# 128-row operands and unused matmuls in the first block, and attention score buffers freed by halves

## The edit

The transposed 16 numbers (`qT`) and the weight (`w1T`) become tiles of 128 rows, whose rows 16 to 127 are set to zero once; VectorE clears `w1T` before its load starts, GpSimd clears `qT`. TensorE issues bf16 matmuls of 512 columns into a spare PSUM bank that nothing reads: six before each turn of `q`, one before each of the last two matmuls of the first layer. In the attention VectorE counts two for each unit, one after each half, and TensorE waits for each half of a score buffer by itself; for tile-0 units VectorE still counts both halves at once.

```diff
-        qT = sb("qT", [NQ, CT * P])
+        qT = sb("qT", [P, CT * P])
...
+        idle_bank = bank("idle_bank", [P, CT * P])
...
             nc.gpsimd.memset(runs_q[:, :], 0.0)
+            nc.gpsimd.memset(qT[:, :], 0.0)
             nc.gpsimd.memset(begins_q[:, :], 0.0).then_inc(blank_runs, 1)
...
             def q_turned(c):
                 act.wait_ge(qT_psum, c + 1)
-                nc.scalar.copy(qT[:, :], qT_bank[0:NQ, :]).then_inc(qT_sbuf, 1)
+                if c == 0:
+                    act.wait_ge(blank_runs, 1)
+                nc.scalar.copy(qT[0:NQ, :], qT_bank[0:NQ, :]).then_inc(qT_sbuf, 1)
...
+            def keep_busy(n):
+
+                for _ in range(n):
+                    nc.tensor.matmul(idle_bank[:, :].rearrange("p (k n) -> p k n", k=CT), const["ident16"][:, :],
+                                     const["ident16"][:, :].unsqueeze(1).broadcast_to((P, CT, P)), start=True, stop=True)
+
             def turn_q(c):
+                keep_busy(6)
                 pe.wait_ge(q_ready, c + 1)
...
                 for f in range(NFC):
+                    if f >= 2:
+                        keep_busy(1)
                     if c * NFC + f >= 2:
                         pe.wait_ge(h_sbuf, c * NFC + f - 1)
...
-                if not first(g, 2):
-                    pe.wait_ge(weighted_done, g - 1)
-                elif u == 1:
+                if first(g, 2) and u == 1:
                     pe.wait_ge(places["v_sbuf"], NCH)
                 if tile == 0:
                     for k in range(heads):
+                        if k % (heads // 2) == 0 and not first(g, 2):
+                            pe.wait_ge(weighted_done, g * 2 + (2 * k // heads - 3))
...
                     own = out[:, half * 512:(half + 1) * 512].rearrange("p (h k) -> p h k", h=per)
-
+                    if not first(g, 2):
+                        pe.wait_ge(weighted_done, g * 2 + (half - 3))
...
-                        in1=near_table[:, head:head + heads, :], op0=ALU.max, op1=ALU.mult).then_inc(weighted_done, 1)
-                    dve.wait_ge(weighted_done, g + 1)
+                        in1=near_table[:, head:head + heads, :], op0=ALU.max, op1=ALU.mult).then_inc(weighted_done, 2)
+                    dve.wait_ge(weighted_done, g * 2 + 2)
...
-                last.then_inc(weighted_done, 1)
+                    if k % (heads // 2) == heads // 2 - 1:
+                        last.then_inc(weighted_done, 1)
...
-                    pool.wait_ge(weighted_done, g + 1)
+                    pool.wait_ge(weighted_done, g * 2 + 2)
...
-            w1T=sb("w1T", [NQ, FFN]), w2T=sb("w2T", [P, NFC, C]), b1=sb("b1", [P, NFC]))
+            w1T=sb("w1T", [P, FFN]), w2T=sb("w2T", [P, NFC, C]), b1=sb("b1", [P, NFC]))
...
+            sp.wait_ge(w1_blank, 1)
+            small = [(const["w1T"][0:NQ, :], ins["L0_attn_a_w1"]),
...
         def _(dve):
+            nc.vector.memset(const["w1T"][:, :], 0.0).then_inc(w1_blank, 1)
             nc.vector.memset(blank[:, 0:2 * C], 0.0)
```

More of the change, by code:

```diff
@@ L1465, in setup @@
         pool_made = stack.enter_context(nc.semaphore("pool_made"))
+        w1_blank = stack.enter_context(nc.semaphore("w1_blank"))
         block = stack.enter_context(nc.Block())
@@ L1477, in _ @@
         def _(sp):
-            small = [(const["w1T"][:, :], ins["L0_attn_a_w1"]),
+            sp.wait_ge(w1_blank, 1)
+            small = [(const["w1T"][0:NQ, :], ins["L0_attn_a_w1"]),
                      (const["w2T"][:, :, :], ins["L0_attn_a_w2"].rearrange("(f p) c -> p f c", p=P)),
```

## The program it belongs to

```python
x = x + attn_a(layernorm(x), ...)      # the first block
x = x + ffn(layernorm(x), ...)         # 8 experts, top 1
x = x + attn_b(layernorm(x), ...)      # the attention
x = x + ffn(layernorm(x), ...)

def attn_a(x, ...):                    # the first block
    attn_out = cumprod(cos(x by heads of 8))
    x1 = layer_norm(x + attn_out, gamma1, beta1)
    q = cumprod(cos(x1[..., :16]))                       # 16 numbers per token
    h = einsum('btq,fq->btf', q, w1) + b1                # 16 -> 512: the FFN's first layer
    ffn_out = einsum('btf,cf->btc', relu(h), w2) + b2    # 512 -> 128
    return layer_norm(x1 + ffn_out, gamma2, beta2)

def attn_b(x, ...):                    # 16 heads of 8, 256 positions, causal
    scores = relu(q @ k.T) * R_hat     # R_hat: a table by head and distance
    attn = softmax(where(causal, -inf, scores) / sqrt(8))
    return (attn @ v) @ Wo + bo
```

## Baseline

| | |
|---|---|
| Time, median of 3 runs | 782.79 us (780.35 to 785.07) |
| Time of the profiled execution | 781.54 us |
| Its span on the core | 779.6 us |
| Busy: TensorE matmuls, weight loads | 550.6 us (71%), 461.2 us (59%) |
| Busy: VectorE, ScalarE, GpSimd | 474.3 us (61%), 381.4 us (49%), 486.8 us (62%) |
| Mean granted TensorE clock | 0.842 of full speed |
| L357, first layer of the FFN, 64 records of 16x512 fp32 | 49.7 us, mean 933 ns |
| L366, second layer, 256 records of 128x128 fp32 | 48.7 us, mean 371 ns |

### One profiled run, no edit

How to read it: one execution, slowest core, us unless ns; L and a number is a source line. 1 busy time by engine, 2 the same in 40 slices (tenths; PEclk the granted TensorE clock), 3 DMA queues, 4 the chain that set the end, 5 groups by cost and what they waited for, 6 DMA issues and landing times. The chain is left out here.

```text
span 779.6 us, 17067 instructions
## 1 busy us (share of the span) xinstructions
PE 550.6 (71%) x5170; PEld 461.2 (59%) x5171; DVE 474.3 (61%) x1724; ACT 381.4 (49%) x693; POOL 486.8 (62%) x497
## 2 busy tenths in 40 slices
PE   0089899940009999376899999999998830079993
PEld 0046555630009999254688888888886820079992
DVE  0468888428914444487688888787884960034451
ACT  1367777534032323066687888878785210022230
POOL 3548776323764556656787878878785617735663
PEclk9997766565559999699799999999999855579997
DMA  9992000000232332448423233232300002333320
GB/s 242 288 292 79 0 2 1 0 0 27 101 109 87 97 92 76 110 133 262 128 80 119 77 106 99 89 112 79 109 27 2 1 0 102 108 94 92 99 87 8
DMA packets 58276, 70.50 MB, mean 90 GB/s; under 512 B 6485, under 2 KB 50778, under 8 KB 55936
## 3 DMA queue, kind: packets, MB, share of 16 engines
q1 hardware_dynamic: 48448, 55.33, 24.7%
q0 software_dynamic: 5568, 12.63, 4.7%
q10 hardware_dynamic: 4224, 2.10, 1.0%
HBM read 38.50 MB, written 30.09 MB: 88 GB/s over the span
## 5 line engine op out<-in xcount | busy, mean ns | idle before, releaser
L1204 POOL TENSOR_TENSOR t_weighted<-t_weighted,t_top 128x1024 f32<-128x1024 f32 x96 | 180.5, 1894 | 40.4 <-DVE t_top L1163 25.6
L637 ACT ACTIVATE e_hidT<-e_hid_bank 128x512 f32<-128x512 f32 x78 | 46.6, 597 | 175.0 <-PE e_hid_bank L719 175.0
L1224 ACT ACTIVATE t_probs<-t_turned 128x512 f32<-128x512 f32 x192 | 104.2, 598 | 10.8 <-PE t_turned L1098 10.8
L1098 PE MATMUL t_turned<-ident,t_weighted 128*128 128x128 f32 x768 | 103.2, 278 | 2.6 <-ACT t_probs L1224 2.6
L711 PE MATMUL e_xT_bank<-ident,e_xt 128*128 128x128 f32 x78 | 22.8, 292 | 105.3 <-DMA e_xt<-slots 102.9
L541 POOL DMA_INDIRECT slots<-routed,slot x64 | 63.6, 994 | 51.5 <-DVE slot L496 32.6
L1171 DVE CUSTOM_DVE_ANT_0 t_weighted<-t_score,table 128x256 f32<-128x256 f32 x256 | 92.8, 421 | 4.5 <-PE t_turned L1098 4.4
L1098 PEld LDWEIGHTS t_turned<-ident,t_weighted 128*128 128x128 f32 x768 | 86.6, 143 | 6.2 <-issue 4.0
L719 PE MATMUL e_hid_bank<-e_xT,e_up_w 128*128 128x128 f32 x624 | 87.1, 284 | 0.1
L729 PE MATMUL e_y_bank<-w,e_hidT 128*128 x624 | 82.7, 276 | 0.2
L719 PEld LDWEIGHTS e_hid_bank<-e_xT,e_up_w 128*128 128x128 f32 x624 | 78.4, 197 | 2.3 <-issue 0.5
(11 more groups left out here) (197 smaller groups left out, 1122.0 us busy)
## 6 DMA issues: line engine op xcount, KB each, us to landing
slots<-blank SPq DMA_DIRECT2D x2, 5011.5 KB, 32.7
e_xt<-slots SPq DMA_DIRECT2D x78, 128.5 KB, 2.1
qs<-query_parts SPq DMA_DIRECT2D x48, 192.0 KB
ks<-key_parts SPq DMA_DIRECT2D x48, 192.0 KB
query_parts<-p_split_q SPq DMA_DIRECT2D x16, 192.0 KB, 2.8
key_parts<-p_split_k SPq DMA_DIRECT2D x16, 192.0 KB, 3.6
values<-v_ones SPq DMA_DIRECT2D x16, 144.0 KB, 2.1
x<-in_L_attn_a_x ACTq DMA_DIRECT2D x8, 256.0 KB, 7.9
```

The source lines that it names most:

```text
L1098: last = nc.tensor.transpose(turned_bank[half][:, j * P:(j + 1) * P], weighted[u % W][:, (half * 4 + j) * P:(half * 4 + j + 1) * P], const ...
L1204: nc.gpsimd.tensor_tensor(view, view, tops[u % W][:, 0:heads].unsqueeze(2).broadcast_to((P, heads, (tile + 1) * P)), ALU.subtract).then_in ...
L1224: nc.scalar.activation(probs[u % 4][:, half * 512:(half + 1) * 512], turned_bank[half][:, :], ACT.Exp).then_inc(exped, 1)
```

## A guess before measuring

First-block steps were bound by a VectorE, ScalarE and GpSimd ring, its end by TensorE, the attention's busiest engine. 782.8 - 3 - 4 + 0.5 - 6 gave about 770; with 2 us for ring effects, 772 us, range 762 to 783.

## On the chip

The kernel now needs 1.0% less time.

The kernel takes 773.25 us (median of 4 runs, 770.71 to 776.85) against 782.68 us before on the same chip: a ratio of 0.990, with a 95% interval of 0.987 to 0.993. The profiled execution has a span of 771.0 us.

The account below looks back on a forecast made before the run.

Parts of the forecast that it names:

- The two layers' matmuls: First block, L357 and L366: a clock staying high for most of the block roughly halves both.
- The clock: First block: 16 rows do not hold 2.4 GHz; 128 rows with dummies in the waits keep it high.
- The block's end: End of first block: TensorE is the path, VectorE waits 4.1 us for L366's last bank; about 4 us gained.
- The steps: First block's steps of about 16 us: 3 us gained of ScalarE's 6.0 us wait for the hidden layer's banks.
- a ring of VectorE, ScalarE and GpSimd: First block: work of these three engines sets the step of about 16 us; little of TensorE's gain lies there.
- The attention: Attention score matmuls: waits of 8.4 and 1.9 us for VectorE; waiting by halves gains 6 us.
- The memsets and the allowance: New memsets near the start cost 0.5 us; 2 us more allowed for ring effects.
- The rival: First block: clock stays at 1.2 GHz, eight dummies add about 2 us in each of seven steps; about 791 us; slower 0.10.

## Looking back

### Why the prediction was right, and which of its terms were not

The forecast was 772 us, and the measured time is 773.25 us. It was a sum of five terms: gains of 3 us in the first block's steps, 4 us at that block's end and 6 us in the attention, a cost of 0.5 us and an allowance of 2 us. Two of the gains were counted too large, and a loss was not foreseen; the allowance and small differences elsewhere made up for most of that. So the total is nearer than its terms, and that is in part luck.

**The main cause.** The first block's gain comes from its end, where VectorE waits for TensorE's last matmuls and these now run at the higher clock: from VectorE's last running product of angles to the routing, 27.96 us instead of 32.19. The attention's gain comes from freeing the score buffers by halves: 204.78 us instead of 208.99. With the first block's part restricted to the last of the eight chunks the kernel took 776.13 us against 780.82 (-0.57%); with the attention's part alone it took 777.44 us against 779.80 (-0.42%). Together that is the measured 1.0%.

**The two layers' matmuls (direction right, size too large).** The forecast expected TensorE's matmuls of the first block's two layers to take about half their time. The first layer's 64 records fell from 49.7 to 38.5 us, the second layer's 256 from 48.7 to 33.2 us. The granted clock had been 0.71 from 67 to 144 us, not 0.50 throughout, so less than a factor of two was left.

**The clock (right).** The forecast read from the trace that matmuls of 16 rows do not hold 2.4 GHz, and expected 128 rows with unused matmuls in the waits to do so. From 67 to 144 us the granted clock rose from 0.71 to 0.93. Neither half of this was enough alone. With 16 rows and the unused matmuls the clock was 0.72 and the kernel took 788.74 us against 779.80. With 128 rows and no unused matmuls it was 0.78, and the kernel took 779.87 us against 779.80, no change.

**The block's end (right).** The forecast took 4 us from VectorE's wait of 4.1 us for the last bank of the second layer. That wait fell to 0.7 us, and the stretch from the last product of angles to the routing is 4.2 us shorter.

**The steps (wrong).** The forecast called the step a ring of VectorE, ScalarE and GpSimd, and yet counted 3 us of ScalarE's 6.0 us of waits for TensorE as a gain. Those waits did fall, to 2.5 us, but the seven steps took 107.54 us where they had taken 107.69. Two things were missed. Of the 6.0 us, read from 60 to 165 us, 3.1 us lay behind the last product of angles, at the block's end, for which the 4 us were counted already. And within the seven steps ScalarE's wait for the hidden layer fell by 1.1 us, while its waits for the turned angles and for GpSimd's norm factors grew by 0.6 and 0.5 us; its waits for other engines came to 30.4 us both before and after. With 128 rows and unused matmuls in all chunks but the last the clock was 0.92 from 67 to 144 us, and the kernel took 781.67 us against 780.82 (ratio 1.0013, 0.9991 to 1.0034): nothing gained, and at most 0.7 us by the interval. The 3 us should have been near 0.

**The attention (mechanism right, size too large).** The forecast counted 6 us of 10.3 us of waits. The halves alone shortened the attention from 208.99 to 204.77 us between its first and last reciprocal, 4.2 us. The first half does start about 0.7 us earlier, as forecast: 0.87 us after the transposes ahead of it instead of 1.54. But one batch, a sequence of 256 tokens, saves only 0.33 us (13.74 to 13.41). The unit's second half still waits for VectorE and starts 0.56 us behind the first instead of 0.34, and another 0.11 us goes between the next transposes and the averages. The 1.9 us of waits for the other kind of unit, which VectorE still frees in one piece, stayed as they were.

**The attention's output (not foreseen).** It took 36.50 us instead of 34.83, since its matmuls stayed longer at half clock. With the halves alone it was 36.42 us; in the six traces of kernels without them, the one before among them, it was 34.8 to 35.1 us. Whether the halves bring this about or only move the moment at which the clock falls stays open.

**The memsets and the allowance.** The 0.5 us counted for the new memsets did not show: the first product of angles came at 36.34 us, before at 36.87. The 2 us allowed for ring effects covered, without being meant for it, part of what the steps, the attention and its output fell short: 3, 1.8 and 1.7 us.

**The rival (its mechanism is real, its condition did not hold).** The forecast's strongest way to a slower time was a clock that stays at 1.2 GHz while eight unused matmuls fill the steps: 2 us more in each of seven steps. With 16 rows and the unused matmuls that is what happened: the seven steps took 116.12 us instead of 107.69, 1.2 us more in each, and the kernel was 1.0% slower. With the padding to 128 rows added, and nothing in the attention, it took 774.35 us. It was the padding that kept the change from this.

### What to carry to other kernels

In this kernel a higher clock was worth what the waits for TensorE on the path were worth: 4 us at the first block's end, where VectorE waited for TensorE's last bank, and nothing clear of noise in seven steps in which TensorE was busy nine tenths of the time but did not set the pace. Before counting a wait as a gain, see in which stretch it lies, so that no gain is counted twice, and look for the wait of the same engine that will take its place. A wait that is split in two gives back only what the second part does not wait for in its turn: read the start of both parts from the timeline, not the length of the first.

### What the runs showed of the hardware

The clock followed what the matmuls were, not only how much of the time TensorE was busy. The busiest kernel, with 16 rows in the first layer and unused matmuls, had TensorE busy 74.06 of 77 us in the first block's steps at a granted clock of 0.72; with the same matmuls padded to 128 rows, rows 16 to 127 all zero, it was busy 61.23 us at 0.93. With 128 rows and no unused matmuls it was busy 60.10 us at 0.78, and no pause was longer than 2.0 us. The Trainium skill ("TensorE: Matmul & The Clock Gate", Part 1: The HAM clock gate) says that the clock is set by how busy TensorE has been recently. Read as a share of busy time, this case's traces go against it, and the measurement decides.

The first block's steps are 14.3 to 16.8 us long in every kernel but the one slowed by unused matmuls, at granted clocks from 0.67 to 0.96. In the last of the seven steps of the kernel after, which is a long one (16.24 us), a VectorE operation that mostly takes 0.20 us took 1.14 us, and it ended with a GpSimd operation that had begun before it; the timelines of VectorE and GpSimd:

```profile
141.34 1.14 DVE L203 TENSOR_SCALAR a_turns<-a_ang 128x64 f32<-128x64 f32 x1
```

```profile
141.15 1.27 POOL L254 TENSOR_TENSOR t<-y,b 128x512 f32<-128x512 f32 x1 [1.39 <-DVE y L195]
```

The first ends at 142.48, the second at 142.42 us. It is so at this place in all eight traces (1.14 us each time), while in the six steps in which this operation meets none of GpSimd's it takes 0.20 us. The Trainium skill ("Trainium Architecture — The Big Picture", What this means for kernel authors) says that VectorE and GpSimd share a pair of ports to SBUF under an exclusive lock; these rows agree with it. No run here took such meetings away, so what share of a step they are stays open.
